# ScalarE's order in the feed-forward part: magnitudes of h ahead of the fifth exit of gate and up, magnitudes of x ahead of the sixth

**Profiler page.** How to read it: one execution, slowest core, us unless ns; L and a number is a source line. 1 busy time by engine, 2 the same in 40 slices (tenths; PEclk the granted TensorE clock), 3 DMA queues, 4 the chain that set the end, 5 groups by cost and what they waited for, 6 DMA issues and landing times.

```text
span 2597.1 us, 42274 instructions; the slowest of 8 cores (2585.8 to 2597.1 us)
## 1 busy us (share of the span) xinstructions
PE 2335.0 (90%) x13128; PEld 985.7 (38%) x13128; DVE 2099.3 (81%) x2492; ACT 1657.3 (64%) x1956; POOL 4.2 (0%) x20
## 2 busy tenths in 40 slices
PE   3789999999999999899998689999999999999997
PEld 2333333333333333333222244444444444444443
DVE  6688989899999999899301589888888889888885
ACT  0446789898988999899999144444434444444442
POOL 0000000000000000000000000000000000000000
PEclk9889999999999999999999799999999999999998
DMA  7433232333322323442310412221111222211211
GB/s 185 106 75 77 66 77 81 79 87 82 86 74 74 82 76 75 109 139 73 89 38 9 125 43 57 58 57 48 49 55 49 58 57 57 57 51 43 57 41 49
DMA packets 99444, 185.23 MB, mean 71 GB/s; under 512 B 44192, under 2 KB 48288, under 8 KB 98080
## 3 DMA queue, kind: packets, MB, share of 16 engines
q1 hardware_dynamic: 98784, 182.50, 26.1%
q10 hardware_dynamic: 448, 0.03, 0.0%
HBM read 138.97 MB, written 43.25 MB: 70 GB/s over the span
## 4 chain that ended last, share of the span: by engine, by line
PE 36%; DVE 33%; issue 15%; DMA 8%; ACT 6%; DVEq 1%; SPq 1%; POOL 0%; ACTq 0%; POOLq 0%
PE ps_o L1526 6%; PE ps_o L1470 5%; PE ps_o L1528 4%; DVE hu L1177 4%; DVE hg L1175 4%; PE ps_a L1509 3%; DMA rb<-rr_s 3%; PE ps_b L1509 3%; ACT expb L1307 3%; PE ps_b L1557 3%; DMA rr_s<-rr 3%; PE ps_b L1560 3%; PE ps_a L1560 2%; PE ps_a L1557 2%; DVE hq L1202 2%
## 5 line engine op out<-in xcount | busy, mean ns | idle before, releaser
L1307 ACT ACTIVATE expb<-ps_a,nbias 128x1024 bf16<-128x1024 f32 x576 | 620.3, 1077 | 91.3 <-PE ps_o L1528 34.0
L1307 ACT ACTIVATE expb<-ps_b,nbias 128x1024 bf16<-128x1024 f32 (+1 forms) x576 | 592.9, 1029 | 57.2 <-PE ps_b L1509 21.8
L1526 PE MATMUL ps_o<-expb,VhX 128*128 128x512 bf16 (+3 forms) x1152 | 430.2, 374 | 22.6 <-DVE U L1028 19.8
L1528 PE MATMUL ps_o<-expb,VhX 128*128 128x512 bf16 (+3 forms) x1152 | 420.1, 367 | 0.0
L1594 PE MATMUL ps_o<-wd_sb,hqT 128*128 128x512 bf16 x1408 | 311.0, 381 | 1.6 <-ACT hqT L1356 1.6
L1557 PE MATMUL ps_b<-wg_sb,xqF 128*128 128x512 bf16 (+1 forms) x768 | 295.4, 385 | 0.2 <-ACT hu L1348 0.2
L1560 PE MATMUL ps_b<-wu_sb,xqF 128*128 128x512 bf16 (+1 forms) x768 | 292.6, 381 | 0.0
L1557 PE MATMUL ps_a<-wg_sb,xqF 128*128 128x512 bf16 (+1 forms) x768 | 279.8, 365 | 6.5 <-ACT hu L1348 6.5
L1560 PE MATMUL ps_a<-wu_sb,xqF 128*128 128x512 bf16 (+1 forms) x768 | 279.6, 364 | 0.0
L1509 PE MATMUL ps_a<-QT,KT 64*128 64x512 bf16 (+1 forms) x1152 | 220.8, 378 | 18.7 <-ACT expb L1307 11.5
L1509 PE MATMUL ps_b<-QT,KT 64*128 64x512 bf16 (+2 forms) x1152 | 213.7, 366 | 11.8 <-ACT expb L1307 5.9
(11 more groups left out here) (134 smaller groups left out, 3381.8 us busy)
## 6 DMA issues: line engine op xcount, KB each, us to landing
x_t<-L_attn_x SPq DMA_DIRECT2D x32, 512.0 KB, 5.1
rb<-rr_s SPq DMA_DIRECT2D x128, 128.0 KB, 4.0
xr<-L_attn_x SPq DMA_DIRECT2D x32, 512.0 KB, 6.0
out<-g_sb SPq DMA_DIRECT2D x32, 512.0 KB, 3.8
xv<-L_attn_x SPq DMA_DIRECT2D x30, 512.0 KB, 3.7
qv<-L_ffn_w_gate SPq DMA_DIRECT2D x22, 512.0 KB, 4.1
qv<-L_ffn_w_up SPq DMA_DIRECT2D x22, 512.0 KB, 4.2
qv<-L_ffn_w_down SPq DMA_DIRECT2D x16, 704.0 KB, 4.6
```

The costliest lines, as they stand in the source:

```text
L1307: ac.activation(expb[:, e % NB, :, j0:512], simp[:, :, j0:512], AF.Exp, bias=nbias[:, s % 2, w:w + 1]).then_inc(ex_ac, 1)
L1526: pe.matmul(ao0[:, j0:512], VhX[:, k, 0:128], expb[:, e % NB, 0, j0:512], start=(k == 0), stop=(k == kvmax - 1), skip_group_check=True)
L1528: pe.matmul(ao1[:, j0:512], VhX[:, k, 64:192], expb[:, e % NB, 1, j0:512], start=(k == 0), stop=(k == kvmax - 1), skip_group_check=True).t ...
```

**Timings so far.**

| | before |
|---|---|
| median time (3 runs) | 2592.61 us |
| profiled execution: time, span of its slowest core | 2598.65 us, 2597.1 us |
| spans of the 8 cores | 2585.8 to 2597.1 us |
| PE busy | 2335.0 us (90%) |
| DVE busy | 2099.3 us (81%) |
| ACT busy | 1657.3 us (64%) |
| 1600 to 1700 us: PE, DVE, ACT busy | 90.77, 89.75, 45.66 us |
| 1600 to 1700 us: granted clock | 0.98 |

**Task.**

```python
def fp4_quant_dequant(x):                      # blocks of 16 along the last dim
    scale = jnp.maximum(jnp.max(jnp.abs(xb), axis=-1, keepdims=True) / 6.0, 1e-12)
    xn = xb / scale
    idx = jnp.searchsorted(_MID, jnp.abs(xn))
    q = _GRID[idx] * jnp.sign(xn) * scale
def fp4_linear(x, w):
    return jnp.einsum('bsk,nk->bsn', fp4_quant_dequant(x), fp4_quant_dequant(w))
def _L0_ffn_ref(x, w_gate, w_up, w_down):      # H, I = 1024, 2816
    h = jax.nn.silu(fp4_linear(x, w_gate)) * fp4_linear(x, w_up)
    return fp4_linear(h, w_down)
...
xn = _layernorm(x, axis=-1)
s = _L0_attn_ref(xn, ...)
g = _silu(_L0_ffn_ref(xn, w_gate, w_up, w_down))
return x + s * g
```

**Modification.** Two calls in ScalarE's list for a tile change places with exits. The magnitudes of h's even half move from behind the fifth exit (`gu_out(t, 4)`) to ahead of it; the magnitudes of x for the tile two ahead move from behind the sixth exit to ahead of it. No instruction is added, removed or changed, and the lists of the other engines stay as they are.

```diff
                 if t > 0:
                     h_out(t - 1, 1)
                 gu_out(t, 3)
+                h_mag(2 * t)
                 gu_out(t, 4)
-                h_mag(2 * t)
-                gu_out(t, 5)
                 if more:
                     x_mag(t + 2)
+                gu_out(t, 5)
                 if t > 0:
                     gate(t - 1)
                 h_out(t, 0)
```

**After the run.** New time over old: 0.9731, so faster.

The changed kernel takes 0.9731 of the time before (95% interval 0.9694 to 0.9768), so 2.3 to 3.1% less; in microseconds about 0.0269 x 2591 = 70 us. The single executions that are compared were 2518.1 and 2521.68 us against 2585.47, 2590.86 and 2592.61 us. (Left out are 2731.35 and 2784.77 us of the changed kernel, in which one die ran at a granted clock of 0.82 to 0.86, and 2736.74 us of the kernel before.)

A forecast was written before the change was run, and what follows sets the result against it. The prediction took a loop between TensorE, ScalarE and VectorE in each feed-forward tile as the bound. Of at most 67 us, or near 44 us if the low clock stays, it took 60 us: 2592.6 - 60 = 2533 us, range 2514 to 2562.

The forecast's parts named there:

- The loop through the fifth exit: Feed-forward tile, about 34 us: hq, transposes, units four and five, exit, magnitudes of h's even half, rounding, back to hq.
- The gain is VectorE's wait: Before the even half's rounding: VectorE's wait for magnitudes should vanish, 2.3 us a tile in 29 full tiles, 67 us.
- the upper bound: At most 67 us gained over tiles 1 to 29, since VectorE then works almost without a pause.
- 1.3 us of margin: ScalarE's fourth exit ends at 2033.33 us, VectorE's scaling of h at 2032.04 us, so ScalarE should not wait for it.
- The feared cost: ScalarE waits for VectorE's scaling and holds up later exits: 1 us more in each of 29 tiles, 2622 us; slower 0.02.
- The x magnitudes then fall ahead of the sixth exit: In ScalarE's order they take the old place of h's magnitudes; the sixth exit should not slip.
- the low clock: TensorE's matmuls after its wait for hq run at 0.63 us, starting 0.43 us apart; about 1 us a tile.
- a second loop: Through the next tile's first exit and the odd half's magnitudes: keeps about 0.8 us a tile, leaving a gain near 44 us.
- something between: The gain chosen for the whole kernel, 60 us, between 44 and 67 us, giving 2533 us.

**Why the prediction was right, and which term was mis-sized.**

The main cause: before, the magnitudes of h's even half (`h_mag(2 * t)`) stood in ScalarE's order behind the fifth exit of gate and up (`gu_out(t, 4)`, with which ScalarE empties the fifth unit of a tile from PSUM), and this exit waits for TensorE. TensorE had waited for `hq`, the rounded odd half of h that VectorE delivers and TensorE transposes; VectorE waited for the magnitudes; so the three engines ran round one loop, and none of them was full. VectorE lost 68.0 us in 28 waits over 1600 to 2550 us; moved ahead of the fifth exit, the magnitudes are ready in time, the waits are 10.0 us in 5, and the kernel takes 0.9731 of its time (0.9694 to 0.9768). With the magnitudes of h moved alone the ratio was 0.9724 (0.9688 to 0.9761); with those of x moved alone 0.9990 (0.9971 to 1.0009). So the first move is the whole of it.

- *The loop through the fifth exit sets the pace, and VectorE has slack in it.* Right. One VectorE instruction more in each tile (1.3 us, in the x scaling just ahead of the wait) changed nothing in the kernel before (ratio 0.9982, interval 0.9961 to 1.0002), and its wait shrank from 54.5 us in 23 places to 22.2 us in 15 over 1600 to 2400 us; in the changed kernel the same instruction cost about 52 us (48 us by its trace). Before, the loop was the limit; after, it is VectorE itself, which waits for no other engine in most tiles.
- *The gain is VectorE's wait: 2.3 us in each of 29 full tiles, 67 us at most.* Right, and the upper bound was reached: one core gained 66.4 us, 62.5 us of it between tiles 1 and 29, and the ratio amounts to 70 us (60 to 79).
- *The magnitudes fit into ScalarE's idle time ahead of the fifth exit, with 1.3 us of margin to VectorE's scaling.* The first half was right, the margin was not: ScalarE now waits 0.37 us for the scaling. The margin was read from a tile in which TensorE, and so the fourth exit, was late by its low clock; at the high clock the exit comes earlier and the margin is used up. The tile ahead of it in the same trace of the kernel before, with TensorE at the high clock, shows it: the exit ended at 1997.88 + 0.59 = 1998.47 us, the scaling only at 1997.12 + 1.62 = 1998.74 us, and VectorE's wait was 1.13 us where it was 2.69 us in the tile that was read. (The rows stand below the list.) The feared cost, exits held up behind a waiting ScalarE, did not come, since the fifth exit waits a further 0.62 us for TensorE.
- *The x magnitudes then fall ahead of the sixth exit, which does not slip.* Right, with 0.1 us to spare: they end at 2023.48 + 1.06 = 2024.54 us, and the sixth exit starts at 2024.66 us, 2.60 us behind the fifth as in the kernel before.
- *If the low clock behind TensorE's wait stays, a second loop through the next tile's first exit and the odd half's magnitudes keeps some 0.8 us a tile; something between, a gain of 60 us.* This is the term that was mis-sized. The low clock all but went: TensorE's wait for `hq` fell from 3.0 to 1.8 us a tile, the matmuls behind it start 0.22 us apart instead of 0.43 us, and the granted clock rose from 0.96 to 1.00 over 1600 to 2400 us. So hardly anything was held back, and the 7 us that the forecast took off the bound for this loop were too much; 2533 us was forecast, about 2520 us measured. The 60 us had been chosen between 44 and 67 us and worked out from no row. The second loop itself is real. With VectorE made 1.3 us a tile slower in the changed kernel, TensorE's waits grew to 3.2 us, the low clock came back (0.96), and VectorE waited up to 1.4 us for the odd half's magnitudes: 13.3 us over 29 tiles, about 0.5 us a tile where the forecast had 0.8 us, and 9 us more than such waits come to in the changed kernel. There they show in a few tiles only (two of 1.47 us in 1600 to 2450 us).

The tile with TensorE at the high clock, ahead of the one from which the margin was read (kernel before; start us, duration us, engine, line):

```profile
1997.12 1.62 DVE L1192 TENSOR_TENSOR hg<-hg,hm 128x1408 f32<-128x1408 f32 x1
...
1997.88 0.59 ACT L1348 ACTIVATE hu<-ps_b 128x512 f32<-128x512 f32 x1
...
2003.29 1.62 DVE L1175 SCALAR_TENSOR_TENSOR hg<-hu,hg 128x1408 f32<-128x1408 bf16 x1 [1.13 <-ACT hu L1369]
```

The low clock came with TensorE's wait: with waits of about 3.0 us it followed in most tiles, with 1.7 us it all but went, and with VectorE's added work, where every second wait was about 3.05 us, it was back. But it was about half of what the loop cost. In the kernel before (core 5), 9 of the 28 tiles between the roundings of tiles 1 and 29 had no matmul at the low clock behind the wait; they took 33.4 us on average, and VectorE waited 1.2 us in them. The other 19 had 4 to 11 such matmuls and took 35.1 us, with a wait of 2.9 us. By this estimate some 1.1 us of the 2.2 us gained in a tile is the order itself, and some 1.1 us the clock that the shorter wait gave back. No run parts the two, since the new order also shortens the wait; the forecast's estimate of 1 us a tile for the low clock fits.

The distances between two starts, 0.43 and 0.22 us, are those of the two clock levels that the Trainium skill gives in "TensorE: Matmul & The Clock Gate", section "Wait — 56ns, not 53.3ns?" (426.7 ns at 1.2 GHz and 215.7 ns at 2.4 GHz for 512 columns); the trace agrees. In "Perfetto Trace Analysis", section "Optimization Strategy", the Trainium skill says of a gap that repeats on the engine that should be full that it can mean too little SBUF or PSUM for the next tile; here the gap of 2.3 us a tile on VectorE went away with no buffer added, by the order of two calls on another engine.

**What to carry to other kernels.**

Where a wait repeats in every tile and no engine is full, follow it round until it comes back to the same engine, and look for work that stands behind a wait it does not need: an engine that works in order passes that wait on. Moving such work ahead is worth at most the idle time of the engine that becomes the limit (here VectorE's 2.3 us of 34.5 us a tile). Adding a little work just ahead of that wait tells beforehand whether there is slack in this place: here it was free while the loop was the limit, and cost its full price and more once VectorE was. A margin read from a tile that is slowed by the very wait in question will not be there once the wait is gone.

**What the runs showed of the hardware that had not been expected.**

How the clock follows a wait is not a matter of its length alone. In the kernel before TensorE waited 2.95 us for `hq` in two tiles that follow one another; behind the first its matmuls ran at the higher level (2.4 GHz: starts 0.21 to 0.22 us apart), behind the second the first five started 0.43 us apart, the lower level (1.2 GHz):

```profile
1993.01 0.78 PE L1575 MATMUL ps_o<-identb,hq 128*128 128x128 bf16 x11 [2.95 <-DVE hq L1202]
1993.62 0.38 PE L1557 MATMUL ps_b<-wg_sb,xqF 128*128 128x512 bf16 x1
1993.83 0.38 PE L1560 MATMUL ps_b<-wu_sb,xqF 128*128 128x512 bf16 x1
...
2026.30 1.33 PE L1575 MATMUL ps_o<-identb,hq 128*128 128x128 bf16 x11 [2.95 <-DVE hq L1202]
2027.43 0.63 PE L1557 MATMUL ps_b<-wg_sb,xqF 128*128 128x512 bf16 x1
```

In the changed kernel waits of 1.74 us left the clock high in nearly all tiles, yet one of 1.97 us (at 2239.62 us) was followed by matmuls 0.43 us apart, and one of 2.12 us (at 2110.87 us) was not. What else decides it was not tried.
